# Operands of two VectorE instructions moved to PSUM in an attention kernel, and one row split placed later

### What does this kernel compute?

```python
# x (16, 1024, 512), adj (1024, 1024), w_qkv (512, 1536), w_proj (512, 512); 8 heads of 64
h = jnp.maximum(_layernorm(x, axis=-1), 0.0)
qkv = (h @ w_qkv).reshape(b, n, 3, H, hd).transpose(2, 0, 3, 1, 4)
q, k, v = (qkv[0], qkv[1], qkv[2])
attn = jnp.einsum('bhnd,bhmd->bhnm', q, k) * hd ** (-0.5)
attn = jnp.where(adj[None, None] == 0, -jnp.inf, attn)
attn = jax.nn.softmax(attn, axis=-1)
o = jnp.einsum('bhnm,bhmd->bhnd', attn, v).transpose(0, 2, 1, 3).reshape(b, n, d)
o = o @ w_proj + b_proj
ln = (o - mu) * jax.lax.rsqrt(var + 1e-5) * ln_gamma + ln_beta   # mu, var over the last axis of o
out = x + o + ln
```

### What does the change do?

Column 0 of the last tile of `ps_t`, which the six transposes of a slot don't use, holds `log_scale`, and the second head's grown maximum reads it there. Column 1 receives a copy of the reciprocal deviation, and the standardised rows are made by a `scalar_tensor_tensor` that broadcasts it, in place of a `tensor_scalar`. `standardise` stands ahead of `low_transposed`, and `grow_max` waits for the ScalarE copy out of `ps_t`. The rows of tile 0 are split in slot 16 (ScalarE) and 17 (GpSimd) and no longer in 10 and 11.

```diff
-SPLIT_AT = {10: 0, 17: 1, 18: 2, 19: 3, 20: 4, 21: 5, 22: 6, 23: 7}
+SPLIT_AT = {16: 0, 17: 1, 18: 2, 19: 3, 20: 4, 21: 5, 22: 6, 23: 7}
...
+        log_scale_2 = ps_t[:, TILES - 1, 0:1]
+        o_dev_2 = ps_t[:, TILES - 1, 1:2]
...
             def grow_max(g):
                 dve.wait_ge(masked, 2 * g + 2)
-                nc.vector.tensor_tensor(grown_max[:, g % 2, 1:2], neg_max[:, 1:2], log_scale[:], ALU.add).then_inc(max_grown[1], 1)
+                since(dve, pt_high, g)
+                nc.vector.tensor_tensor(grown_max[:, g % 2, 1:2], log_scale_2, neg_max[:, 1:2],
+                                        ALU.add).then_inc(max_grown[1], 1)
...
                 dve.wait_ge(o_dev, n)
+                since(dve, o_normed, n - 1)
+                nc.vector.tensor_copy(o_dev_2, o_aff[:, a, 1:2]).then_inc(o_dev_kept, 1)
+                dve.wait_ge(o_dev_kept, n)
                 since(dve, out_ready, n - 2)
-                nc.vector.tensor_scalar(norm_t[:, t % 2, :], o_t[:, a, :], o_mv[:, a, 0:1], o_aff[:, a, 1:2],
-                                        ALU.subtract, ALU.mult).then_inc(o_normed, 1)
+                nc.vector.scalar_tensor_tensor(
+                    out=norm_t[:, t % 2, :], in0=o_t[:, a, :], scalar=o_mv[:, a, 0:1],
+                    in1=o_dev_2.broadcast_to([P, D]), op0=ALU.subtract, op1=ALU.mult).then_inc(o_normed, 1)
...
                     grow_max(g)
+                    if three_ago:
+                        standardise(b + three_ago[1], three_ago[0])
                     if g:
                         low_transposed(g - 1)
-                    if three_ago:
-                        standardise(b + three_ago[1], three_ago[0])
...
+            nc.vector.tensor_copy(log_scale_2, log_scale[:]).then_inc(scale_kept, 1)
+            dve.wait_ge(scale_kept, 1)
             run(batch)
```

More of the change, by code:

```diff
@@ L234, in build @@
         scale_ready = sem("scale_ready")
+        scale_kept = sem("scale_kept")
         w_high = sem("w_high")
@@ L278, in build @@
         o_dev = sem("o_dev")
+        o_dev_kept = sem("o_dev_kept")
         o_normed = sem("o_normed")
```

### Where does the old version spend its time?

How to read it: one execution, slowest core, us unless ns; L and a number is a source line. 1 busy time by engine, 2 the same in 40 slices (tenths; PEclk the granted TensorE clock), 3 DMA queues, 4 the chain that set the end, 5 groups by cost and what they waited for, 6 DMA issues and landing times.

```text
span 3398.8 us, 81180 instructions
## 1 busy us (share of the span) xinstructions
PE 3238.5 (95%) x29218; PEld 1969.9 (58%) x29218; DVE 2871.7 (84%) x5033; ACT 2774.9 (82%) x4486; POOL 2535.8 (75%) x2295
## 2 busy tenths in 40 slices
PE   5899999999999999999999999999999999999997
PEld 3565655656566565665656556565565655656554
DVE  6779889798888988889798888988889888897886
ACT  5787888888788887888878788887888878888774
POOL 6468778596786968768597785967869687685865
PEclk9999999999999999999999999999999999999998
DMA  5587777878777887787887778787787877888764
GB/s 180 115 154 163 146 147 165 151 161 155 158 153 148 165 157 158 148 150 163 157 165 146 147 158 151 160 156 155 153 150 163 156 160 146 152 158 158 164 122 102
DMA packets 1586813, 519.91 MB, mean 153 GB/s; under 512 B 1502064, under 2 KB 1534832, under 8 KB 1586416
## 3 DMA queue, kind: packets, MB, share of 16 engines
q1 hardware_dynamic: 1586416, 514.73, 76.4%
HBM read 109.84 MB, written 37.75 MB: 43 GB/s over the span
## 4 chain that ended last, share of the span: by engine, by line
PE 56%; issue 17%; DVE 15%; POOL 6%; ACT 3%; DMA 2%; SPq 1%; DVEq 0%; POOLq 0%; ACTq 0%
PE ps_f L490 20%; PE ps_s L444 17%; PE ps_o L472 12%; DVE ps_s L616 7%; PE ps_t L453 6%; DMA pt<-p_half 2%; POOL p_half L1005 2%; DVE grown_max L609 2%; DVE pt L603 1%; DVE neg_max L616 1%; ACT probs_even L882 1%; DVE o_st L659 1%; DVE norm_t L669 1%; POOL mask L1068 1%; ACT p_half L867 1%
## 5 line engine op out<-in xcount | busy, mean ns | idle before, releaser
L616 DVE CUSTOM_DVE_ANT_0 ps_s<-ps_s,mask,score_scale 128x1024 f32<-128x1024 f32 x1024 | 1279.1, 1291 | 217.5 <-PE ps_s L444 204.0
L1005 POOL TENSOR_TENSOR p_half<-probs_even,p_half 128x1280 f16<-128x1280 f32 x256 | 670.0, 2617 | 438.6 <-ACT p_half L867 436.8
L1005 POOL TENSOR_TENSOR p_half<-w_stage,p_half 128x1280 f16<-128x1280 f32 x256 | 671.6, 2624 | 329.5 <-ACT p_half L867 329.5
L472 PE MATMUL ps_o<-pt,v 128*64 128x256 f16 x12288 | 771.0, 275 | 30.9 <-DMA pt<-p_half 22.1
L472 PEld LDWEIGHTS ps_o<-pt,v 128*64 128x64 f16 x12288 | 634.2, 110 | 220.0 <-issue 196.6
L855 ACT ACTIVATE pt<-ps_t 128x768 f16<-128x768 f32 x512 | 414.5, 810 | 320.4 <-PE ps_t L453 320.1
L882 ACT ACTIVATE probs_even<-ps_s,grown_max 128x1024 f32<-128x1024 f32 x512 | 567.8, 1111 | 111.8 <-issue 88.2
L490 PE MATMUL ps_f<-ht,w_hi 128*128 128x512 f16 x2024 | 644.7, 380 | 0.2 <-DVE q_lo L645 0.2
L882 ACT ACTIVATE w_stage<-ps_s,grown_max 128x1024 f32<-128x1024 f32 x512 | 569.2, 1113 | 69.8 <-issue 47.1
L444 PE MATMUL ps_s<-k_hi,q_lo 64*128 64x512 f16 x2048 | 397.9, 384 | 95.2 <-ACT probs_even L882 65.8
L603 DVE TENSOR_TENSOR pt<-ps_t,pt 128x768 f16<-128x768 f32 x512 | 484.8, 947 | 0.5 <-ACT pt L855 0.5
(11 more groups left out here) (119 smaller groups left out, 5196.9 us busy)
## 6 DMA issues: line engine op xcount, KB each, us to landing
w_stage<-in_x SPq DMA_DIRECT2D x128, 256.0 KB, 3.1
inv_b<-inv_rows SPq DMA_DIRECT2D x512, 64.0 KB, 2.7
xt<-in_x SPq DMA_DIRECT2D x124, 256.0 KB, 3.0
out<-xt SPq DMA_DIRECT2D x120, 256.0 KB, 3.1
pt<-p_half SPq DMA_TRANSPOSE x512, 5.0
pt<-in_adj SPq DMA_DIRECT2D x2, 2048.0 KB, 18.0
inv_rows<-inv_turned SPq DMA_DIRECT2D x256, 16.0 KB
w_stage<-in_L_gnn_w_qkv SPq DMA_DIRECT2D x4, 768.0 KB, 8.1
```

Source lines behind the costliest of these rows:

```text
L472: last = nc.tensor.matmul(to[h * HD:(h + 1) * HD], v[:, w // 2, ve, t, col:col + HD], pt[:, c % 2, :, h * TILES + t, pe_, :], start=(t == ...
L616: nc.vector.tensor_tensor_reduce(ps_s[:, h, :], ps_s[:, h, :], mask[:, j, :], score_scale[:], HUGE, ALU.add, ALU.min, neg_max[:, h:h + 1]) ...
L1005: nc.gpsimd.tensor_tensor(p_half[:, g % 2, :, 1, :], blocks[g % 2][:, 0:TURNED, :], p_half[:, g % 2, :, 0, :], ALU.subtract).then_inc(p_sp ...
```

### How fast was the old version?

| | |
|---|---|
| median time | 3396.6 us |
| the profiled execution: its own time, its span | 3400.91 us, 3398.8 us |
| granted TensorE clock | 0.993 |
| TensorE matmul busy | 3238.5 us (95%) |
| VectorE busy | 2871.7 us (84%), 5033 instructions |
| ScalarE busy | 2774.9 us (82%) |
| GpSimd busy | 2535.8 us (75%) |
| chain that ended last | PE 56%, issue 17%, DVE 15%, POOL 6%, ACT 3%, DMA 2% |

### Did it help?

Change in run time: -2.4%.

The changed kernel takes 3314.9 us (median of four runs, 3312.3 to 3316.3) beside 3396.2 us for the kernel before: 81.3 us less, a ratio of 0.976 (95% interval 0.9744 to 0.9777). The forecast was 3341 us.

The account below looks back on a forecast made before the run. TensorE was taken to bound the kernel, lacking mostly a wait for the exponentials (86.7 us ended by ScalarE). 65% of that, 56 us, off 3396.6 gave 3341 us, between 3312 and 3372, with 0.93 for faster.

Parts of the forecast that it names:

- the mechanism: Second head's grown maximum: VectorE held off while GpSimd holds SBUF, as both inputs lie there; 520 ns mean, 159 shortest.
- What VectorE saves: Grown maximum with one input in PSUM: about 0.17 us each time, so 512 x 0.35 = 179 us less on VectorE.
- What of it TensorE gets back: TensorE's waits for exponentials ahead of the scores: 65% of 86.7 us, 56 us; delays under roughly half a microsecond hidden.
- the 65%: Share of TensorE's 86.7 us wait for exponentials taken as saved, 56 us; late DMA and late GpSimd work remain.
- The standardised rows: New row form on VectorE: about 744 ns plus some 0.2 us for copy and wait, beside 938; nothing gained or lost.
- The row split: Moving GpSimd's 1.2 us row split out of slot 11 eases the first 14 slots a little; no time given.
- The way to the other side: Small copy waits for GpSimd, row form adds full length, GpSimd paces first 14 slots: about 3412 us; slower 0.04.
- the whole 42 us of the copies: Small copies of the reciprocal deviation waiting for GpSimd as the grown maximum did: 0.35 us x 120 = 42 us.

### Why was the prediction right, and where its size was off?

The forecast was faster by 56 us, with a range of 3312 to 3372 us; the kernel became faster by 81.3 us, to 3314.9 us, only 2.9 us inside the low end of that range. The direction and the mechanism were right, and the sum was too small.

**The main cause.** The second head's grown maximum, an addition on one number per row, had both of its inputs in SBUF and was held off until the GpSimd instruction then running had ended. In the kernel before it took 520 ns in the mean and up to 2482 ns, and 320 of 512 instances were held by more than 50 ns, each to within 20 ns of the end of a GpSimd instruction. The second exponential waits for it and the next scores wait for that exponential. With this one operand read from PSUM and nothing else changed, the mean fell to 158 ns and the kernel took 3322.6 us, 73.9 us less than before. With it alone put back into the changed kernel the time rose by 63.8 us to 3378.7. The Trainium skill, "SBUF — State Buffer", section "Who interferes with whom", says that a VectorE instruction with two SBUF inputs contends with a GpSimd one that reads SBUF, and that one with at most one SBUF input, outside the modes that use two ports, does not. The traces agree for this instruction beside GpSimd's two-input instructions of 256 columns and more: 520 ns in the mean with two SBUF inputs, 157 with one in PSUM, and 154 with the second input made a constant in the instruction. They differ from the first half for two other kinds of GpSimd instruction, which read SBUF and held nothing (last section).

**What VectorE saves.** The prediction took 0.35 us off each of 512 instances, 179 us. The trace shows 266.4 less 80.6, which is 186 us.

**What of it TensorE gets back: the step that was mis-sized.** The prediction said that a delay under roughly half a microsecond is hidden in a slot (the work on one pair of heads and 128 query rows, 6.23 us where TensorE never waits), and the trace of the kernel before bears it out after the first element: of 111 grown maxima held by 50 to 450 ns, 3 were followed by a wait ahead of the next scores; of 123 held by more than 550 ns, 122 were. It then took 65% of the 86.7 us that TensorE waited for exponentials ahead of the scores, 56 us, because late DMA and late GpSimd work would remain. No row stands behind the 65%. Those waits fell to 27.1 us, so 69% or 59.6 us. But 16.3 us of the 86.7 lie in the first 255 us, where 14.1 remain, and between 255 us and the last slot they fell from 66.2 to 8.8 us: in the steady part there was next to nothing else behind them. The waits of TensorE in that part (us in all, times, longest), before and after:

```profile
PE ps_s L444 <- ACT probs_even L882: 48.7, 80, 2.1
...
PE ps_s L444 <- ACT w_stage L882: 17.5, 34, 2.2
```

```profile
PE ps_s L451 <- ACT w_stage L897: 4.7, 3, 2.0
PE ps_s L451 <- ACT probs_even L897: 4.1, 2, 2.1
```

And the prediction counted only these waits. The span became 84.3 us shorter: 65.0 us less idle time ahead of all scores, 4.7 us less ahead of the value matmuls, and 14.3 us less busy time of TensorE for the same instructions. Two things go into the 14.3 us. TensorE was busy for 37.7 us of the kernel before at the lower of its two granted clock levels (1.2 GHz), and for 32.9 us of the changed one; a score matmul starts 213 ns after the one before it there and 108 ns at the upper level (2.4 GHz), so about half of that difference, 2.4 us, is the clock (an estimate). The other 11.9 us go with the number of waits: the matmul ahead of a wait counts in full, while without a wait the next one starts before it has ended (a value matmul lasts 273 ns and the next starts 30 ns after it). With the clock's part taken off, the three kernels in which the grown maximum is held, with 163 to 167 waits of TensorE longer than 0.15 us, were busy 3217.8 to 3219.6 us, and the four in which it is not, with 50 to 62 waits, 3205.9 to 3209.0 us, about 0.1 us per wait.

**The standardised rows: nothing gained or lost, and that held in the changed kernel.** The prediction put the new form at 744 ns plus 0.2 us for the copy, beside 938. Measured were 747 and 162. With the rows put back alone the changed kernel took 3312.0 us beside 3314.9, no difference within the intervals. On the kernel before, where the grown maximum is still held, the new form and its earlier place gave 9.9 us (3386.6 us); which of the two did it, and by which wait, no run separates.

**The row split: undersized.** The prediction said that moving 1.2 us of GpSimd's work, the low part of 128 rows of the next element, out of slot 11 of 32 would ease things a little, and gave it no time. It was worth 10.6 us with the grown maximum free (3322.6 beside 3312.0 us) and 7.9 us with it held (3386.6 beside 3378.7). Around slot 11 GpSimd has 9.5 us of work where a slot is 6.23, and it hands the delay on to the probabilities, whose DMA then holds the value matmuls in slot 13. With the grown maximum free, that slot took 7.27 us before the split was moved and 6.42 after, and the value matmuls' waits for the DMA fell from 23.7 to 12.0 us. So the 56 us lacked 10.6 us here and the rest in the step above.

**The way to the other side.** The rival outcome of about 3412 us rested on the small copy being held like the grown maximum, on the new row form costing its full length on top, and on GpSimd setting the pace of the first 14 slots. The copy has one SBUF input and took 162 ns. The row form took 747 ns in place of 938. The first 14 slots took 91.8 us in the mean over the elements after the first, 89.2 us with the grown maximum alone changed, and 88.2 us with the split moved as well: VectorE's hold set the pace of most of them, and GpSimd that of slot 13. The 3412 us don't follow from the terms given either: with no gain left and the whole 42 us of the copies added, the sum would be 3438.6 us.

### What carries over to other kernels?

Compare the minimum with the mean of every small VectorE instruction: one that takes 159 ns at best and 520 in the mean may be held, and if GpSimd holds it, the ends of its long instances fall on the ends of GpSimd's, as all 320 did here. The cheapest cure for an instruction of one column is to have no second input in SBUF: a constant in the instruction did it as well as a PSUM operand and needs neither a bank nor a wait. It pays only where somebody waits: the same cure on the rows was worth nothing once the grown maximum was free. And when an engine is filled in one stretch, look there for work that can stand a few slots later.

### What did the runs show of the hardware that was not expected?

- Not every GpSimd instruction that reads SBUF held the two-input VectorE instruction. In the kernel before, 73 grown maxima began during a GpSimd power of one column (0.55 us), 43 of them with more than 170 ns of it left, and none took more than 161 ns. Two began during the GpSimd `tensor_scalar` of 1024 columns that makes the mask (3.6 us), with 1.26 and 2.62 us of it left, and took 161 ns each; so did two in each of the other two kernels with the operand in SBUF (158 to 161 ns). The additions and products of one column (0.19 us) cost at most 51 ns more. Of GpSimd's two-input instructions of 256 to 1280 columns, each delayed every grown maximum that began more than 195 ns before its end, 318 of 318.
- A `tensor_scalar` of 512 columns is held too, though only one of its inputs is a full tensor: of 120 standardised rows in their old form, 88 took 589 ns or more, up to 2051, where the others took 530 to 534, and each of them began beside a GpSimd instruction of 512 or 1280 columns and ended 0.28 us after the end of it. A `tensor_scalar` of one column never was, in 512 instances. The Trainium skill, "SBUF — State Buffer", section "Who interferes with whom", says that `tensor_scalar` can enter a mode that uses two ports and then contends with GpSimd; the holds agree with it, though no run here shows the mode itself. The `scalar_tensor_tensor` with one input in PSUM and its per-row scalar in SBUF took 746 to 749 ns each time.
